# Tokens made further ahead in the 8-wide and 64-wide attention of a four-layer transformer, with the projections dealt over a group and two memsets moved

**Profile.** One profiled execution on the slowest core, in us unless ns is written; L12 is line 12 of the kernel. 1 busy time (PEld: TensorE's weight loads), 2 busy tenths in 40 slices (PEclk: granted clock), 3 DMA queues, 4 the chain that ended last, 5 costly groups with the idle time before them and its releaser, 6 DMA issues. The chain is left out here.

```text
span 1319.4 us, 31973 instructions
## 1 busy us (share of the span) xinstructions
PE 1142.5 (87%) x12058; PEld 793.5 (60%) x12058; DVE 746.0 (57%) x1641; ACT 668.8 (51%) x1209; POOL 287.3 (22%) x314
## 2 busy tenths in 40 slices
PE   4689888798688987899786799999999999998698
PEld 2256666466356665466574466676666666666466
DVE  7368877424257775444697445555555555556422
ACT  1256655554367765333678455544454554553263
POOL 6434442010334520100646100000000000000131
PEclk9789999899789999999999999999999999999899
DMA  6544543000545550000100311111111111111101
GB/s 207 149 109 101 121 105 67 1 1 1 111 108 123 120 124 2 0 1 1 65 1 1 128 34 33 32 38 39 34 32 32 32 35 41 36 32 35 30 25 40
DMA packets 41462, 73.53 MB, mean 56 GB/s; under 512 B 8144, under 2 KB 29072, under 8 KB 37776
## 3 DMA queue, kind: packets, MB, share of 16 engines
q1 hardware_dynamic: 40880, 71.17, 21.8%
q10 hardware_dynamic: 480, 0.96, 0.2%
HBM read 40.59 MB, written 14.73 MB: 42 GB/s over the span
## 5 line engine op out<-in xcount | busy, mean ns | idle before, releaser
L597 DVE TENSOR_REDUCE top<-att_s_ps 128x8 f32<-128x1024 f32 x128 | 156.0, 1219 | 61.0 <-PE att_s_ps L745 60.7
L1790 PE MATMUL att_m_ps<-att_ht,w 128*128 128x256 f32 x512 | 121.0, 390 | 13.3 <-ACT att_ht L1625 13.3
L1648 ACT ACTIVATE att_probs<-att_t_ps 128x512 f32<-128x512 f32 x128 | 71.4, 599 | 83.4 <-PE att_t_ps L1834 83.4
L1790 PEld LDWEIGHTS att_m_ps<-att_ht,w 128*128 128x128 f32 x512 | 89.3, 189 | 36.9 <-ACT att_ht L1625 14.4
L1632 ACT COPY att_qk<-att_m_ps 128x512 f32<-128x512 f32 x128 | 75.1, 586 | 68.5 <-PE att_m_ps L1790 68.5
L1709 DVE RECIPROCAL att_recip<-att_sum_ps 128x512 f32<-128x512 f32 x32 | 107.3, 3352 | 2.5 <-PE att_sum_ps L1858 1.0
L508 ACT ACTIVATE att_probs<-att_t_ps,all_masked_cols 128x1024 f32<-128x1024 f32 x64 | 71.3, 1115 | 71.5 <-PE att_t_ps L774 71.1
L1830 PEld LDWEIGHTS att_t_ps<-att_qk 64*128 64x128 f32 x1024 | 77.8, 187 | 44.9 <-issue 28.3
L506 ACT ACTIVATE att_probs<-att_t_ps,all_masked_cols 128x1024 f32<-128x1024 f32 x64 | 71.3, 1115 | 58.8 <-PE att_t_ps L774 58.7
L1608 POOL TENSOR_TENSOR tokens<-tokens,att_gated_bias 128x256 f32 (+1 forms) x16 | 11.8, 735 | 406.1 <-DVE att_xn L308 406.0
L1830 PE MATMUL att_t_ps<-att_qk 64*128 64x128 f32 x1024 | 95.3, 304 | 0.4 <-DVE att_top_t L1693 0.4
(11 more groups left out here) (252 smaller groups left out, 2319.2 us busy)
## 6 DMA issues: line engine op xcount, KB each, us to landing
att_spread<-att_recip SPq DMA_DIRECT2D x256, 64.0 KB, 2.0
q_scratch<-att_q_parts SPq DMA_DIRECT2D x16, 384.0 KB, 2.5
k_scratch<-att_k_parts SPq DMA_DIRECT2D x16, 384.0 KB, 6.1
q_stack<-q_scratch SPq DMA_DIRECT2D x32, 192.0 KB
k_stack<-k_scratch SPq DMA_DIRECT2D x32, 192.0 KB
q_stack<-q_scratch SPq DMA_DIRECT2D x32, 128.0 KB
k_stack<-k_scratch SPq DMA_DIRECT2D x32, 128.0 KB
gates_l<-gate_scratch SPq DMA_DIRECT2D x1, 4096.0 KB, 11.9
```

The source lines that it names most:

```text
L597: nc.vector.tensor_reduce(top[n % 2][:].rearrange("p (r k) -> p r k", r=2)[:, :, QUAD * half:QUAD * (half + 1)], s_ps[:].rearrange("p (r h ...
L1648: nc.scalar.activation(probs[b][:, BANK * c:BANK * (c + 1)], t_ps[c % 2][:], ACT.Exp, scale=SCALE64).then_inc(t_free[c % 2], 1)
L1790: last = nc.tensor.matmul(m_ps[i % 2][:, C * k:C * (k + 1)], m.w3[:, at:at + 128], ht[:], start=True, stop=True)
```

**Timings so far.**

| what | value |
|---|---|
| time, median of 3 runs | 1324.66 us (1322.02 to 1327.72) |
| profiled execution, its own time | 1321.08 us |
| its span | 1319.4 us |
| TensorE (PE) busy | 1142.5 us, 87% |
| VectorE (DVE) busy | 746.0 us, 57% |
| ScalarE (ACT) busy | 668.8 us, 51% |
| GpSimd (POOL) busy | 287.3 us, 22% |
| mean granted TensorE clock | 0.969 of full |
| 72 to 300 us (layer 0's attention, steady, and the start of its MLP): PE, DVE, ACT busy | 197.73, 147.13, 132.49 of 228 us |
| 390 to 620 us (layer 1's attention, steady, and its MLP): PE, DVE, ACT busy | 206.65, 143.93, 129.25 of 230 us |
| 860 to 1190 us (layer 3's attention): PE, DVE, ACT busy | 316.93, 181.91, 165.00 of 330 us |

**Computes.**

```python
def ada_attention(x, cond, mask):          # layer 0; layer 1 differs in norm and has no rotary
    h = layer_norm(x) * g + b
    h = h * (1 + scale(cond)) + shift(cond)
    q, k, v = h @ wq + bq, h @ wk + bk, h @ wv + bv      # 16 heads, width 8
    q, k = rotary(q), rotary(k)
    p = softmax(where(mask, q @ k.T / sqrt(8), -inf))
    return x + (p @ v) @ wo + bo

def gated_attention(x, cond):              # layer 3
    h = layer_norm(x) * (1 + sc) + sh      # sc, sh, gate from silu(cond) @ W_mod + b_mod
    q, k, v = split(h @ W_qkv)             # 16 heads, width 64
    p = softmax(q @ k.T / 8)
    return x + gate * ((p @ v) @ W_out + b_out)
```

**Patch.** In the 8-wide layers the tokens are transposed and modulated 12 sequences ahead and not 11. Over the four sequences of group g the five projections of group g + 2 are issued as two, two, one and none in layer 0 (before: one, two, two and none, the second of a pair behind the transposition) and as before in layer 1, though ahead of the transposition; VectorE's rotations and copies and ScalarE's evacuations are placed to match, and the token statistics move to the second half of the first and last sequence. The third pair of stacks is filled by GpSimd at the start of layer 0's attention and no longer by VectorE in the setup stage, and the load of the third stack's mask waits for it. In the 64-wide layer VectorE normalizes and TensorE transposes the tokens of group g + 2 at the end of step g, ScalarE modulates those of group g + 1 first thing in step g, and the second half of the value projection stands ahead of the weighted products of the second sequence. Two steps leave the hardware loop. Three runs of idle matmuls, which keep TensorE's clock up, are shorter.

```diff
@@ -218,7 +218,7 @@
...
             pe.wait_ge(s.rows_in, 16)
-            keep_running(nc, m, idle_ps[:], 4)
+            keep_running(nc, m, idle_ps[:], 2)
@@ -226,8 +226,6 @@
...
                 nc.vector.memset(m.top[p][:], 0.0)
-            nc.vector.memset(m.k_stack[2][:], 0.0)
-            nc.vector.memset(m.q_stack[2][:], 1.0)
@@ -338,7 +336,7 @@
...
     out_bias = m.rows[:, D * ROWS.index(f"l{layer}_bo"):][:, 0:D]
-    AHEAD = 2 * G + G - 1
+    AHEAD = 3 * G
     with ExitStack() as ctx:
@@ -393,6 +391,8 @@
...
             for u in range(STACKS):
+                if u == 2 and layer == 0:
+                    sp.wait_ge(s.cleared, 2)
                 masks(u)
@@ -418,6 +418,9 @@
...
             done = 0
+            if layer == 0:
+                nc.gpsimd.memset(k_stack[2][:], 0.0).then_inc(s.cleared, 1)
+                nc.gpsimd.memset(q_stack[2][:], 1.0).then_inc(s.cleared, 1)
@@ -515,7 +518,7 @@
...
                     norm(k + G)
-                if not rotate and k % G == G - 1:
+                if not rotate and k < 2 * G and k % G == G - 1:
                     evacuate(k // G, 0)
@@ -526,13 +529,11 @@
...
                     by_channel(n - 3)
-                if not rotate and g + 2 < NG and b == 1:
-                    evacuate(g + 2, 0)
                 exps(n, 1)
...
                     modulate(k)
-                if not rotate and g + 2 < NG and b == 1:
-                    evacuate(g + 2, 1)
+                if not rotate and g + 2 < NG and b < 2:
+                    evacuate(g + 2, b)
                 if k + 1 < NB:
@@ -638,16 +639,20 @@
...
+            TURNS = [(0, 0), (1, 1), (1, 0), (2, 1)]
+
             def between(g, b, slot):
-                if b == 0 and g > 1:
-                    (stats_out, stats_in)[slot](g - 2)
-                if b in (1, 2) and rotate and g + 2 < NG:
-                    rotated(g + 2, 2 * b - 1 - slot)
-                if b == 3 and slot == 1 and g + 2 < NG:
+                if rotate and g + 2 < NG and (b, slot) in TURNS:
+                    rotated(g + 2, TURNS.index((b, slot)))
+                if (b, slot) == (2, 0) and g + 2 < NG:
                     values(g + 2)
-                if b == 3 and slot == 0 and g > 0:
+                if (b, slot) == (3, 0) and g > 0:
                     residual(g - 1)
+                if (b, slot) == (0, 1) and g > 1:
+                    stats_in(g - 2)
+                if (b, slot) == (3, 1) and g > 1:
+                    stats_out(g - 2)
@@ -827,7 +832,7 @@
...
                 transposed(k)
-            keep_running(nc, m, s_ps[:, 0:BANK], 8 if layer else 6)
+            keep_running(nc, m, s_ps[:, 0:BANK], 6 if layer else 5)
             scores(0, 0)
@@ -849,16 +854,14 @@
...
                 scores_by_key(n, 1)
-                if b == 1 and front:
-                    project(g + 2, 1 if rotate else 2)
-                if b == 2 and front:
-                    project(g + 2, 3)
+                if b < 3 and front:
+                    project(g + 2, 2 * b)
                 if b == 3 and g > 0:
...
                     transposed(n + AHEAD)
-                if b < 3 and front and (rotate or b != 1):
-                    project(g + 2, 2 * b)
+                if b < 2 and front and rotate:
+                    project(g + 2, 2 * b + 1)
             turn_mixed(NB - 3)
@@ -1649,12 +1652,11 @@
...
             def step(g, p, more):
+                if more:
+                    modulate(g + 1)
                 for b in range(G3):
                     n = g * G3 + b
-                    exps(n, b, (0,))
-                    if more and b == 0:
-                        modulate(g + 1)
-                    exps(n, b, (1,))
+                    exps(n, b, (0, 1))
                     if more:
@@ -1664,9 +1666,11 @@
...
             step(0, 0, True)
-            with act.Fori(0, NG3 // 2 - 1) as i:
+            with act.Fori(0, NG3 // 2 - 2) as i:
                 step(2 * i + 1, 1, True)
                 step(2 * i + 2, 0, True)
+            step(NG3 - 3, 1, True)
+            step(NG3 - 2, 0, True)
             step(NG3 - 1, 1, False)
@@ -1722,12 +1726,10 @@
...
-            def step(g, more):
+            def step(g, more, front):
                 for b in range(G3):
...
                     follows = b == 0 or more
-                    if more and b == 0:
-                        norm(g + 1)
                     if not first:
@@ -1744,6 +1746,8 @@
...
                         top_by_head(n + 1, 1 - b)
+                    if front and b == 1:
+                        norm(g + 2)
@@ -1755,16 +1759,19 @@
...
             norm(0)
+            norm(1)
             first_high()
...
             top_by_head(0, 0)
-            step(0, True)
-            with dve.Fori(0, NG3 // 2 - 1) as i:
-                step(2 * i + 1, True)
-                step(2 * i + 2, True)
-            step(NG3 - 1, False)
+            step(0, True, True)
+            with dve.Fori(0, NG3 // 2 - 2) as i:
+                step(2 * i + 1, True, True)
+                step(2 * i + 2, True, True)
+            step(NG3 - 3, True, True)
+            step(NG3 - 2, True, False)
+            step(NG3 - 1, False, False)
             divide(NB - 2, 0, 1)
@@ -1870,7 +1877,7 @@
...
-            def step(g, p, more):
+            def step(g, p, more, front):
@@ -1878,8 +1885,6 @@
...
                     scores_by_key(n, b, p, 0)
-                    if more and b == 0:
-                        transposed(g + 1)
                     if more and b == 1:
@@ -1890,6 +1895,8 @@
...
                         scores(*scores_next, 1)
+                    if more and b == 1:
+                        project_v(g + 1, v_tiles[1])
                     if b == 1 and not first:
@@ -1898,14 +1905,14 @@
...
                         project_qk(g + 1, k_tiles)
-                    if more and b == 1:
-                        project_v(g + 1, v_tiles[1])
                     scores_by_key(n, b, p, 1)
...
                     sums(n, b)
+                    if front and b == 1:
+                        transposed(g + 2)
@@ -1916,11 +1923,14 @@
...
             turn_tops(0, 0)
-            step(0, 0, True)
-            with pe.Fori(0, NG3 // 2 - 1) as i:
-                step(2 * i + 1, 1, True)
-                step(2 * i + 2, 0, True)
-            step(NG3 - 1, 1, False)
+            transposed(1)
+            step(0, 0, True, True)
+            with pe.Fori(0, NG3 // 2 - 2) as i:
+                step(2 * i + 1, 1, True, True)
+                step(2 * i + 2, 0, True, True)
+            step(NG3 - 3, 1, True, True)
+            step(NG3 - 2, 0, True, False)
+            step(NG3 - 1, 1, False, False)
             for half in range(2):
```

More of the change, by code:

```diff
@@ L366, in attention8 @@
                  "split", "split0", "full0", "rotary_in", "q_swap_mm", "k_swap_mm", "q_turn", "k_turn", "full", "q_split", "k_split",
-                 "q_out", "k_out", "stack0", "stack1", "stack2", "v_mm", "v",
+                 "q_out", "k_out", "cleared", "stack0", "stack1", "stack2", "v_mm", "v",
                  "s_mm", "s_free", "top_mm", "top_t", "t_mm", "t_free",
```

**Predicted.** TensorE was taken to bound the kernel where the change acts, so its removed waits count. 17 (64-wide) + 11 (8-wide) + 3 (setup) = 31 us off 1324.66 gave 1294; predicted 1295 us, range 1283 to 1310.

**Effect.** The edit saved 2.9% of the run time.

The changed kernel took 1283.72 us (median of 4 runs, 1282.13 to 1290.6) against 1323.34 us for the kernel before beside it: a ratio of 0.971, 95% interval 0.9662 to 0.9758, or 39.6 us less. The profiled execution's span fell from 1319.4 to 1280.4 us.

The account below looks back on a forecast made before the run.

Parts of the forecast that it names:

- 64-wide layer, 17 us forecast: 64-wide layer: TensorE's waits for modulated tokens and behind the output's gating go, taking off 17 us.
- Both waits: 64-wide layer: projections waiting for modulated tokens, 13.3 us, all but about 1 us to go; weighted products behind gating, 5.9 us, covered.
- nothing on VectorE or ScalarE is full there, so little should come back: 64-wide layer: neither engine is full, so few new waits should replace those removed; 17 us taken off.
- 8-wide layers, 11 us forecast: 8-wide layers: token waits of some 12 us and perhaps 3 us for key stacks go, a third of the 12 returns; net 11 us.
- The waits for tokens that the longer lead was to remove: 8-wide layers: first projection waits 14.3 us for the last sequence's tokens; twelve sequences ahead removes some 12 us in the steady loop.
- The earlier rotation: 8-wide layers: the keys' split starts about one sequence sooner, saving perhaps 3 of 7.4 us of waits for the key stack.
- A third of the 12 us: 8-wide layers: this share of the removed token waits turns into scores waiting for VectorE's maxima, already 20.1 us.
- an extra token in the prologue: Prologue: its cost is paid for by the shorter idle runs outside the setup; no separate size given.
- TensorE busy for 88 per cent in the 8-wide layers: 8-wide layers: the starting figure for TensorE's busy share, about 88 per cent, for taking TensorE as the bound.
- Setup, 3 us forecast: Setup: VectorE loses memsets of 1.76 and 3.47 us, TensorE's idle matmuls are halved; the barrier falls some 3 us earlier.
- halving TensorE's run of idle matmuls: Setup: the run, 6.10 us and ending at 28.3 us, is halved, helping the barrier fall some 3 us earlier.
- The way to the other side: 96 sequences: exponentials and maxima late by about 0.6 us each, 58 us against 31, about 1352 us; slower given 0.03.

**Why the prediction was right, and where its terms were not.**

The forecast was 1295 us, 1283 to 1310, from 31 us of gain; 1283.7 us were measured, 39.6 us less than before, 0.7 us inside the lower end of that range. The direction and the mechanism held: **TensorE bounds these stages, and it no longer waits for tokens that were made too late.** Its waits for modulated tokens fell from 27.6 to 3.0 us over the 8-wide and the 64-wide layers, and its idle time by 25.4 us over the span. In the 8-wide layers the longer lead is what does it, together with the dealing of the projections: with the lead put back to 11 sequences, and the projections behind the transposition again as that lead needs, the kernel took 1305.9 us, 22.2 us more, with 12.3 us more of waits for modulated tokens, 7.1 us more for divided products, and as much idle time in those stages as before the change (75.1 against 72.4 us; 58.4 us in the changed kernel). Two of the three terms were mis-sized, in opposite directions, and 7 to 8 us of clock that nobody forecast came on top; that the total still fell into the range is in part luck.

- **64-wide layer, 17 us forecast, 10.5 us measured.** Both waits went as said: 13.3 to 1.0 us for the modulated tokens, 5.9 to 0.6 us for the gating. The step that failed is "nothing on VectorE or ScalarE is full there, so little should come back". VectorE is busy for only 55 per cent of that stage, but it has no slack at the end of a step, where the normalization had been put: 0.48 us of statistics, their aggregation and copy, then the copy of the maxima, then 0.62 us of normalizing, while TensorE has 1.06 us of sums to cover them. It now waits 0.45 us for the normalized tokens, in twelve of the steps, 5.4 us; about 2.6 us came as smaller new waits (1.4 us of issue, 1.2 us for ScalarE). Putting the normalization ahead of the copy of the maxima brought the 5.4 us only to 4.1 us and no gain that the timed runs could show (1282.1 us), as the statistics still stand in front. Over the layer, 17.6 us of waits lost and some 8 us gained make the 9.7 us by which its idle time fell. With the 64-wide part of the change alone, the stage was 10.3 us shorter as well.

- **8-wide layers, 11 us forecast, 25.2 us measured (16.2 and 9.0).** The waits for tokens that the longer lead was to remove went (14.3 to 2.0 us). The earlier rotation was to take 3 us from the waits for the key stacks, and 2.9 us went (7.4 to 4.5 us): in layer 0, the one that rotates, 5.7 to 2.2 us, where three traces of the old order lie between 5.1 and 6.5 us, while layer 1's went from 1.7 to 2.3 us. A third of the 12 us was to turn into waits for VectorE's maxima; it was 1.7 us (20.1 to 21.8). Left out was the wait of the transposition for the divided products, 4.3 us before and 0.5 us after. Neither half of the change removes it alone: it was 3.3 us with the longer lead alone and 7.6 us with the dealing and the lead of 11. Together idle time fell by 14.1 us. The other 11.1 us are busy time of TensorE: 3.6 us by the shorter runs of idle matmuls (six matmuls of 0.59 us), which the forecast had set against an extra token in the prologue, though that token is only moved there; and the rest, some 7.5 us, put down to the clock, for which it had no term. The mean granted clock of the two stages was 0.92 and 0.93 before and 0.95 in both after, means of stretches at the full 2.4 GHz and at the half, 1.2 GHz. The forecast also began from TensorE busy for 88 per cent in the 8-wide layers, which had part of the MLP in it; the attention stages by themselves were 83 per cent busy.

- **The dealing pays only with the lead.** The lead alone made the kernel 12.3 us faster (1310.5 us) and took 8.6 us of idle time from the two stages: the waits for the key stacks rose to 10.5 us. Dealing with the lead of 11 took none. With both it is 14.1 us. The 8-wide and setup parts without the 64-wide one made 25.7 us, where the forecast's terms give 14.

- **Setup, 3 us forecast, 3.8 us measured.** Two memsets of 1.76 and 3.47 us were taken from VectorE. With the idle time before them its mask work starts 6.4 us earlier, but it takes 7.8 and not 5.1 us, as it now runs beside longer memsets of GpSimd (below). So VectorE reaches the statistics of the tokens at 13.18 and not 16.95 us. The forecast also counted on halving TensorE's run of idle matmuls, but that run was not what the barrier waited for: it ended at 28.3 us before, and GpSimd's last table at 29.2 us.

- **The way to the other side**, exponentials and maxima late by 0.6 us in each of the 96 sequences, did not come: no wait of TensorE for exponentials or maxima grew by more than 1.7 us in all.

- **What stays open.** Some 7 to 8 us of the 39.6 are busy time at a higher granted clock and are not explained. With the 64-wide part alone the kernel was 18.5 us faster (12.6 to 19.6 us by the interval), though that layer got only 10.3 us shorter; 5.4 us of the rest lay in layer 0's attention, whose code was untouched and whose idle time was the same (38.7 and 38.9 us), at a clock of 0.95 instead of 0.92. The kernel before, traced a second time, had 0.92 again there. That the change frees the clock by filling TensorE's pauses does not account for this part, as this kernel did not fill them there. But the clock differs between executions of one kernel as well: the kernel before ran in 1313.5 us at a mean clock of 0.976 and in 1324.3 us at 0.967. The Trainium skill, "TensorE: Matmul & The Clock Gate", Part 1, says that the gate looks at activity in a free-running way, so that the same kernel shows a different amount of slow clock from run to run. By that rule the two traces of the kernel before should differ, and they do in layer 1's attention (0.93 and 0.95, 203.1 and 201.1 us), but not in layer 0's; whether a change elsewhere moves the clock there, or three traces are too few, is not settled by these runs. Nor were the three moves of the 64-wide part, the two memsets and the shorter runs of idle matmuls run one by one.

**What to carry to other kernels.**

When the tokens of a pipelined stage are asked for too late, one more step of lead takes the waits for them (14.3 to 2.0 us here). Then look for what the next link of the chain asks for, and move that too, or a part of the waits only changes its name: with the lead alone the waits for the key stacks rose from 7.4 to 10.5 us. Before work is put "at the end of the step", read that spot in the timeline of the engine that has to make it: a share of busy time over the stage says nothing on the half microsecond in which the other engine wants it. And compare two traces by the idle time of the bounding engine, stage by stage: for 8-wide attention stages of the same code it stayed within 1.3 us over three traces, whereas busy time moved by up to 6.4 us with the granted clock.

**What the runs showed of the hardware.**

Small work of VectorE beside a GpSimd memset lasted until that memset was over. VectorE's mask work in the setup of the kernel before, with GpSimd's memsets:

```profile
11.84 1.06 DVE L233 TENSOR_SCALAR setup_valid<-setup_mask 32x128 f32<-32x128 uint8 x1
...
12.77 1.94 POOL L180 MEMSET v_pad<- 128x2048 f32 x1
...
13.34 1.52 DVE L237 TENSOR_SCALAR setup_below<-setup_valid 32x256 f32<-32x256 f32 x1
...
14.89 1.95 DVE L239 CAST setup_mask_bias<-setup_below 32x128 bf16<-32x128 f32 x1
14.96 1.80 POOL L180 MEMSET v_pad<- 128x2048 f32 x1
```

and in the changed kernel:

```profile
5.42 0.15 DVE L231 TENSOR_SCALAR setup_valid<-setup_mask 32x128 f32<-32x128 uint8 x1
...
5.89 7.11 POOL L178 MEMSET q_stack<- 128x4096 bf16 x2
...
6.28 3.26 DVE L235 TENSOR_SCALAR setup_below<-setup_valid 32x256 f32<-32x256 f32 x1
9.57 3.49 DVE L237 CAST setup_mask_bias<-setup_below 32x128 bf16<-32x128 f32 x1
```

The operation on 32 x 256 elements took 3.26 us and ended about where the first of GpSimd's two memsets (7.11 us for both) would end; before it took 1.52 us and ended at 14.86 us, 0.15 us behind a shorter memset. The cast took 3.49 us and ended with the second memset, at 13.0 us; before it took 1.95 us and ended at 16.84 us, with a memset that ended at 16.76. The first operation on the mask took 0.15 us ahead of the memsets, and 1.06 us where GpSimd was still in one, which ended at 12.83 us. The Trainium skill, "SBUF — State Buffer", section "SBUF: two separate sides", on the shared port pair, says that VectorE in a two-port mode and GpSimd lock each other out for a whole instruction and do not share; these rows fit that, though no row shows the mode. Not everything waits so: a memset of VectorE's own that ran beside GpSimd's long one in the kernel before took 1.76 us, as the one ahead of it did. So two memsets of 5.2 us taken from VectorE brought only 3.8 us: the mask work slid from short memsets of GpSimd under long ones.

The mean granted clock of layer 0's attention was 0.92 in both traces of the kernel before and 0.94 to 0.96 in the same stage of all six others, of which one had not a line of it changed. That is one trace of each kernel, and it does not show that the change made the difference.
